# A window of two scatters and one-at-a-time gather groups in a routed feed-forward kernel

## The chip, the cores and the metric

The kernel runs on one NeuronCore of one Trainium2 chip. The metric is the device time of one execution in microseconds (us). TensorE (PE in the profile), VectorE (DVE), ScalarE (ACT), GpSimd (POOL) and SyncE (SP) each work through their own instruction list in order and meet at semaphores. Transfers are issued by SP, ACT and POOL; the indirect ones, whose row addresses lie in a tensor, are issued by POOL.

## The reference, cut to what matters

```
xn  = layernorm(x)                                 # 2 x 1024 rows of 256
att = windowed attention + depthwise taps + projection + normalisation on xn
gate: sigmoid(xn @ gate_w.T), best 2 of 4 groups, best 6 of 16 experts -> 6 weights per row
for e in 16 experts:  out += w[:, e] * ((silu(xn @ g[e].T) * (xn @ u[e].T)) @ d[e].T)
out += silu(xn @ sg.T) * (xn @ su.T) @ sd.T        # shared expert
return x + att + out
```

The routing depends on the data: each of the 2048 rows goes to 6 of the 16 experts.

## The kernel before, in words

The rows lie in SBUF as 16 columns ("tokens") of 128 partitions. After the norm, the routing and the shared expert, every routed copy of a row gets a slot in a DRAM table `xs_dram`, in which the rows of one expert fill whole tiles of 128. There are 111 tiles (`NT`).

**Scatters (lines 577 to 590).** POOL issues 96 indirect transfers, one per token and choice (16 x 6), each of 128 rows of 1088 bytes from `xrow` into `xs_dram`. Scatter n waits, at lines 581 to 583, until the scatter `FLIGHT_AHEAD` (2) before it has landed when n is under `PACED` (40), and until the one `FLIGHT` (3) before it has landed from there on. From line 584 it also waits until `(n - PACED) * 3 // 5` tiles are past their middle step on DVE (`mid_ok`).

**Tiles.** SP loads tile t from `xs_dram` into a ring of seven (line 485). Three loads wait for scatters (`READY`, line 66): tile 0 for the first 30, tile 15 for the first 54, tile 39 for all 96. SP's list is in order, so what it issues behind such a load (the stores of finished tiles at line 490, among others) stands too. PE transposes the tile (line 973), multiplies by the expert's gate and up weights (983), ACT applies silu (725), DVE forms the product (1524, the middle step, which counts `mid_ok`), PE transposes and multiplies down (999, 1006), ACT or DVE copies the result out (745, 1548), and SP stores it to `y_dram`. Between middle steps DVE carries the attention, a fixed number of its operations per tile (`attention_quota`), and after it the normalisation (lines 1562 to 1592).

**Fetches (lines 598 to 610).** The expert results come back by 96 more indirect transfers on POOL, gathers of 128 rows of 1 KB from `y_dram` into SBUF. They are put in 42 groups (`FETCHES`, line 123): 24 groups of three tokens, 6 of two, 12 of one. A group goes to one of seven places (`place_of`); `got[place]` counts 16 for each transfer that landed there, and `fetched(n)` is the number of transfers that went to group n's place up to and including group n. A group waits until enough tiles are stored (`stored`, at groups 0, 18, 24, 30 and 36: 69, 87, 99, 105 and 111 tiles) and until its place has been read (`added`); otherwise POOL issues group after group.

**Adds (line 1597).** DVE adds group n into `yacc` once it has landed. Adds 0 to 22 stand in DVE's list behind the middle step of tile 76 + 14 n // 9 (`ADD_AT`, line 125); the rest follow after the last tile. The output leaves in five chunks, each when its adds are done; the last chunk waits for add 41.

Of the kernel before, what the change touches and what calls it, by code (L numbers as in the profile page):

```python
# [48 lines left out]


LANES = 6
FLIGHT_AHEAD, FLIGHT = 2, 3
PACED = 40
YRING = 4

WINDOW_OPS = (41, 41, 41, 41)
# [73 lines left out]
def place_of(n):  # L130

    return n % FEW if n < 2 * FEW else n % PLACES


def before_at(n):


    return next((m for m in range(n - 1, -1, -1) if place_of(m) == place_of(n)), None)


def fetched(n):


    return sum(last - first for first, last, _ in (FETCHES[m] for m in range(n + 1) if place_of(m) == place_of(n)))
# [49 lines left out]
def build(nc, x, wall, wexp, consts, out):  # L194
    ctx = ExitStack()
    with ctx:
# [11 lines left out]
        def sem(name):  # L208
            return ctx.enter_context(nc.semaphore(name))
# [103 lines left out]
        got = [sem(f"got{i}") for i in range(PLACES)]  # L313
# [59 lines left out]
        def normed(engine, n):  # L373

            both = sum(m in SHARED_NORMS for m in range(n + 1))
            engine.wait_ge(xn_ok, 2 * (n + 1) - both)
            if n in SHARED_NORMS:
                engine.wait_ge(xn_odd, both)
# [136 lines left out]
        @block.gpsimd  # L515
        def _(pool):
            nc.gpsimd.memset(ident[:, :], 0.0).then_inc(gen, 1)
            nc.gpsimd.memset(mask8[:, :], 1.0).then_inc(gen, 1)
            nc.gpsimd.memset(expo[:, :], -0.5).then_inc(gen, 1)
            nc.gpsimd.memset(zrow[:, :], 0.0).then_inc(zeros, 1)  # L520
            pool.wait_ge(gen, 3)
            nc.gpsimd.affine_select(out=ident[:, :], in_=ident[:, :], compare_op=ALU.not_equal, fill=1.0, base=0,
                                    pattern=[[-1, P]], channel_multiplier=1).then_inc(masks, 1)
            nc.gpsimd.affine_select(out=mask8[:, :], in_=mask8[:, :], compare_op=ALU.is_ge, fill=0.0, base=0,
                                    pattern=[[-C, WIN]], channel_multiplier=1).then_inc(gen, 1)
            pool.wait_ge(gen, 4)
            nc.gpsimd.affine_select(out=mask8[:, :], in_=mask8[:, :], compare_op=ALU.is_ge, fill=0.0, base=C - 1,
                                    pattern=[[C, WIN]], channel_multiplier=-1).then_inc(masks, 1)

            def power(q):  # L530

                c0, c1 = XCHUNKS[q]
                pool.wait_ge(stat, q + 1)
                nc.gpsimd.tensor_tensor(rstd[:, c0:c1], mv[:, c0:c1, 1], expo[:, 0:c1 - c0], ALU.pow).then_inc(rstd_ok, 1)

                pool.wait_ge(rstd_ok, q + 1)
                nc.gpsimd.tensor_tensor(mv[:, c0:c1, 0], mv[:, c0:c1, 0], rstd[:, c0:c1], ALU.mult).then_inc(shift_ok, 1)

            def split_lo(m):

                pool.wait_ge(wsplit_hi, m + 1)
                nc.gpsimd.tensor_tensor(w_lo[:, m, :], raw[:, m, :], w_hi[:, m, :].bitcast(F32), ALU.subtract
                                        ).then_inc(wsplit_lo, 1)

            def split_hi(m):

                pool.wait_ge(raw_in[m], 16)
                nc.gpsimd.tensor_copy(w_hi[:, m, :], raw[:, m, :]).then_inc(wsplit_hi, 1)

            def lo(u):  # L550

                pool.wait_ge(ihi_ok, u + 1)
                nc.gpsimd.tensor_tensor(in_lo[:, u % SILS, :], sil[:, u % SILS, :], in_hi[:, u % 2, :].bitcast(F32), ALU.subtract
                                        ).then_inc(ilo_ok, 1)

            nc.gpsimd.memset(prod[:, 1, 0:P], 1.0).then_inc(gen, 1)
            nc.gpsimd.memset(seg[:, :], 1.0).then_inc(gen, 1)
            nc.gpsimd.iota(lane_f[:, :], [[0, 1]], base=0, channel_multiplier=1,
                           allow_small_or_imprecise_dtypes=True).then_inc(tables, 1)
            pool.wait_ge(gen, 6)  # L560
            nc.gpsimd.affine_select(out=prod[:, 1, P:2 * P], in_=prod[:, 1, 0:P], compare_op=ALU.is_ge, fill=0.0, base=-1,
                                    pattern=[[1, P]], channel_multiplier=-1).then_inc(tables, 1)
            nc.gpsimd.memset(seg[:, :].rearrange("p (c e) -> p c e", e=NE)[:, :, 0:1], 0.0).then_inc(tables, 1)
            for q in range(len(XCHUNKS)):
                power(q)
            split_lo(0)
            for m in range(1, SHARED):
                split_hi(m)
                split_lo(m)
            for u in range(LO_POOL):  # L570
                lo(u)


            pool.wait_ge(pad_zeros, 16 * NE)
            normed(pool, VISITS - 1)
            pool.wait_ge(weights_ok, 1)
            for n in range(TOK * TOP):
                c, k = divmod(n, TOP)
                if n % (4 * TOP) == 0:
                    pool.wait_ge(slots_ok, c // 4 + 1)  # L580
                landed_one = n - (FLIGHT_AHEAD if n < PACED else FLIGHT)
                if landed_one >= 0:
                    pool.wait_ge(sent[landed_one % LANES], 16 * (landed_one // LANES + 1))
                if (n - PACED) * 3 // 5 > 0:

                    pool.wait_ge(mid_ok, (n - PACED) * 3 // 5)
                o = c * KEEP + k
                nc.gpsimd.indirect_dma_start(xs_dram[0:DONE[max(d for d in DONE if d <= c)] * P, :],  # L588
                                             bass.IndirectOffsetOnAxis(slot_i[:, o:o + 1], 0), xw[:, c, :], None
                                             ).then_inc(sent[n % LANES], 16)  # L590


            def stored(c):

                for i in range(YRING):
                    pool.wait_ge(put[i], 16 * len(range(i, DONE[c], YRING)))

            for n, (first, last, k) in enumerate(FETCHES):
                if k == 0 and first in DONE:
                    stored(first)  # L600
                if before_at(n) is not None:

                    pool.wait_ge(added, before_at(n) + 1)
                elif n >= FEW:
                    pool.wait_ge(att_ok, 2 * B)
                for c in range(first, last):
                    o, there = c * KEEP + k, (c - first) * H
                    nc.gpsimd.indirect_dma_start(places[place_of(n)][:, there:there + H], None,  # L608
                                                 y_dram[0:DONE[max(d for d in DONE if d <= first)] * P, :],
                                                 bass.IndirectOffsetOnAxis(slot_i[:, o:o + 1], 0)).then_inc(got[place_of(n)], 16)  # L610
# [1107 lines left out]
```

## Time and profile before

| | us |
|---|---|
| median of 3 runs | 454.19 (453.0 to 459.58) |
| the profiled execution, its own time | 454.39 |
| its span in the trace | 452.6 |
| PE busy | 401.5 |
| DVE busy | 363.3 |
| POOL busy | 232.8 |

The profiled execution's own time is 1.8 us more than its span, and 0.2 us more than the median. Busy shares are averages over stages: scatters run from 60.7 to 209 us, tiles from about 114 to 424 us, gathers from 306.5 to 444 us.

### The profile page before, as it was taken

To read this page: it belongs to the slowest core of one execution; us is meant where nothing else is said; L and a number is where in the kernel's file an instruction comes from. 1 tells how busy PE (TensorE), PEld (TensorE's weight loads), DVE (VectorE), ACT (ScalarE), POOL (GpSimd) and SP (SyncE) were. 2 spreads that over 40 slices of the span, in tenths; PEclk is the share of its full clock that TensorE was granted. 3 is DMA by queue.
4 is the path that set the end of the run, shared out by engine and by line. 5 is a ranking of instruction groups with operands and counts; after the bars stand their busy time and mean duration, and the time that the engine had idled before them with its cause. 6 is when DMAs were issued, how large, how long until landed. Compare 5 with 4: busy or idle time off the path is not lost.

```text
span 452.6 us, 7297 instructions
## 1 busy us (share of the span) xinstructions
PE 401.5 (89%) x1989; PEld 309.3 (68%) x1989; DVE 363.3 (80%) x593; ACT 225.3 (50%) x616; POOL 232.8 (51%) x221
## 2 busy tenths in 40 slices
PE   7798999997899999998999999989989999999200
PEld 7687888886567677676776777767667777767200
DVE  2869972976499999999999999999995355479961
ACT  3654443235264444654577765675447644554200
POOL 3531146765677777773000000007787777778871
PEclk9898899999699999999999999999999999999855
DMA  7998332243556666677743333336657996665662
GB/s 172 337 412 350 137 115 96 75 138 145 175 168 198 198 211 205 194 213 205 226 121 97 99 105 109 111 89 177 186 168 205 284 237 183 179 193 164 195 174 75
DMA packets 55878, 80.55 MB, mean 178 GB/s; under 512 B 8480, under 2 KB 47264, under 8 KB 55584
## 3 DMA queue, kind: packets, MB, share of 16 engines
q1 hardware_dynamic: 44064, 52.02, 37.4%
q0 software_dynamic: 9216, 25.96, 18.9%
q10 hardware_dynamic: 2560, 2.10, 1.7%
q8 instruction: 19, 0.31, 0.3%
q14 instruction: 19, 0.16, 0.1%
HBM read 43.48 MB, written 36.57 MB: 177 GB/s over the span
## 4 chain that ended last, share of the span: by engine, by line
PE 35%; DVE 20%; DMA 18%; issue 13%; POOL 6%; SPq 3%; ACT 2%; DVEq 1%; POOLq 0%; ACTq 0%
DMA xs_dram<-xrow,slot_i 15%; PE gate L983 14%; PE ps_y L1006 10%; POOL xs_dram L588 6%; DVE qkv L1086 3%; DVE prod L1086 3%; PE ps_y L999 3%; PE up L973 3%; DVE yacc L1606 2%; DVE inter_s L1524 2%; PE misc L1033 2%; DVE sc L1086 2%; SPq L428 1%; DVE yacc L1590 1%; SPq L466 1%
## 5 line engine op out<-in xcount | busy, mean ns | idle before, releaser
L983 PE MATMUL gate<-wrec,xgT 128*128 x444 | 153.0, 468 | 3.1 <-ACT xgT L717 2.0
L588 POOL DMA_INDIRECT xs_dram<-xrow,slot_i x96 | 108.0, 1125 | 51.5 <-DMA xs_dram<-xrow,slot_i 21.4
L1006 PE MATMUL ps_y<-wrec,interT 88*128 x444 | 114.2, 379 | 0.0
L608 POOL DMA_INDIRECT gat<-y_dram,slot_i x50 | 55.9, 1118 | 112.3 <-DMA y_dram<-y_s 97.7
L983 PEld LDWEIGHTS gate<-wrec,xgT 128*128 128x128 f32 x444 | 76.6, 192 | 29.3 <-issue 5.9
L1006 PEld LDWEIGHTS ps_y<-wrec,interT 88*128 88x128 f32 x444 | 75.4, 190 | 6.4 <-issue 0.3
L1524 DVE SCALAR_TENSOR_TENSOR inter_s<-gate,xg,gate_s 128x176 f32<-128x176 f32 x111 | 43.6, 393 | 39.1 <-ACT gate_s L725 38.3
L725 ACT ACTIVATE gate_s<-gate 128x176 f32<-128x176 f32 x111 | 35.3, 318 | 72.0 <-PE ps_y L999 67.2
L745 ACT ACTIVATE y_s<-ps_y 128x256 f32<-128x256 f32 x107 | 41.1, 384 | 52.4 <-PE up L973 49.9
L999 PEld LDWEIGHTS ps_y<-ident,inter_s 128*88 128x88 f32 x222 | 26.6, 123 | 37.5 <-issue 18.9
L973 PE MATMUL up<-ident,xg 128*128 128x128 f32 x222 | 43.5, 277 | 5.5 <-DMA xg<-xs_dram 5.5
L999 PE MATMUL ps_y<-ident,inter_s 128*88 128x128 f32 x222 | 42.4, 273 | 5.0 <-DVE y_s L1548 2.8
L973 PEld LDWEIGHTS up<-ident,xg 128*128 128x128 f32 x222 | 31.5, 144 | 18.5 <-DMA xg<-xs_dram 7.0
L717 ACT ACTIVATE xgT<-up 128x256 f32<-128x256 f32 x107 | 40.5, 379 | 4.8 <-PE up L973 4.5
L732 ACT ACTIVATE interT<-ps_y 88x256 f32<-88x256 f32 x107 | 39.9, 373 | 1.1 <-PE ps_y L999 1.1
L1086 DVE TENSOR_TENSOR prod<-sc,qkv 128x1024 f32<-128x1024 f32 x32 | 38.4, 1214 | 0.1
L1086 DVE TENSOR_TENSOR sc<-sc,prod 128x1024 f32<-128x1024 f32 x28 | 34.1, 1218 | 0.2
L1086 DVE TENSOR_TENSOR prod<-qkv 128x1024 f32<-128x1024 f32 x28 | 33.6, 1216 | 0.0
L1086 DVE TENSOR_TENSOR qkv<-qkv,prod 128x1024 f32<-128x1024 f32 (+1 forms) x28 | 33.0, 1178 | 0.1
L608 POOL DMA_INDIRECT prod<-y_dram,slot_i x20 | 21.6, 1080 | 6.1 <-issue 5.2
L646 ACT ACTIVATE qkv<-misc 128x192 f32<-128x192 f32 x40 | 15.0, 439 | 18.9 <-PE misc L874 18.8
L608 POOL DMA_INDIRECT spare<-y_dram,slot_i x16 | 20.4, 1276 | 4.9 <-issue 4.3
(215 smaller groups left out, 628.1 us busy)
## 6 DMA issues: line engine op xcount, KB each, us to landing
xg<-xs_dram SPq DMA_DIRECT2D x111, 136.0 KB, 2.6
y_dram<-y_s SPq DMA_DIRECT2D x111, 128.0 KB
wrec<-wexp SPq DMA_DIRECT2D x14, 608.0 KB, 15.6
xs_dram<-zrow SPq DMA_DIRECT2D x1, 2176.0 KB, 12.6
xs_dram<-zrow SPq DMA_DIRECT2D x16, 136.0 KB, 1.8
xn_dram<-xrow SPq DMA_DIRECT2D x8, 256.0 KB, 3.4
qkv<-xn_dram SPq DMA_DIRECT2D x8, 256.0 KB, 5.2
xs_dram<-xrow,slot_i POOLq DMA_INDIRECT x96, 2.7
```

The lines of the kernel that those rows point to most:

```text
L588: nc.gpsimd.indirect_dma_start(xs_dram[0:DONE[max(d for d in DONE if d <= c)] * P, :], bass.IndirectOffsetOnAxis(slot_i[:, o:o + 1], 0), x ...
L608: nc.gpsimd.indirect_dma_start(places[place_of(n)][:, there:there + H], None, y_dram[0:DONE[max(d for d in DONE if d <= first)] * P, :], b ...
L717: nc.scalar.activation(xgT[:, t % 2, :], guB[t % 2][:, 0:H], ACT.Copy).then_inc(xt_sb, 1)
L725: nc.scalar.activation(gate_s[:, t % 2, :], guA[t % 2][:, 0:I], ACT.Silu).then_inc(gate_ok, 1)
L732: nc.scalar.activation(interT[:, t % 2, :], ps_y[0:HALF, t % 2 * 2 * H + H:(t % 2 + 1) * 2 * H], ACT.Copy).then_inc(it_sb, 1)
L745: nc.scalar.activation(y_s[:, t % YRING, :], ps_y[:, t % 2 * 2 * H:t % 2 * 2 * H + H], ACT.Copy).then_inc(y_sb, 1)
L973: last = nc.tensor.transpose(guB[t % 2][:, k * P:(k + 1) * P], xg[:, t % RING, k * P:(k + 1) * P], ident[:, :])
L983: last = nc.tensor.matmul(guA[t % 2][:, 0:2 * I], xgT[:, t % 2, k * P:(k + 1) * P], wrec[:, bass.ds(record + k * 2 * I, 2 * I)], start=(k ...
L999: last = nc.tensor.transpose(ps_y[0:HALF, o:o + P], inter_s[:, t % 2, k * HALF:(k + 1) * HALF], ident[:, :])
L1006: last = nc.tensor.matmul(ps_y[:, t % 2 * 2 * H:t % 2 * 2 * H + H], interT[:, t % 2, k * P:(k + 1) * P], wrec[0:HALF, bass.ds(record + KT ...
L1086: do(nc.vector.tensor_tensor(o, a, b, op))
L1524: nc.vector.scalar_tensor_tensor(inter_s[:, t % 2, :], guA[t % 2][:, I:2 * I], xg[:, t % RING, bass.ds(weight, 1)], gate_s[:, t % 2, :], A ...
```

## The change

`FLIGHT_AHEAD` goes, `FLIGHT` becomes 2 for all scatters, and `PACED` becomes 36, so scatter n waits for `(n - 36) * 3 // 5` middle steps, for n of 38 and more (before: `(n - 40) * 3 // 5`, for n of 42 and more). Each group of gathers but the first now waits until every transfer of the group before it has landed.

```diff
-FLIGHT_AHEAD, FLIGHT = 2, 3
-PACED = 40
+FLIGHT = 2
+PACED = 36
...
-                landed_one = n - (FLIGHT_AHEAD if n < PACED else FLIGHT)
+                landed_one = n - FLIGHT
...
                 elif n >= FEW:
                     pool.wait_ge(att_ok, 2 * B)
+                if n:
+
+                    pool.wait_ge(got[place_of(n - 1)], 16 * fetched(n - 1))
                 for c in range(first, last):
```

## Rows read from the trace of the kernel before

**Rows 1.** The page's slices: POOL, busy tenths in 40 slices.

```profile
POOL 3531146765677777773000000007787777778871
```

**Rows 2.** Chain that ended last, in order of time: start, duration, what.

```profile
60.67 2.69 DMA xs_dram<-xrow,slot_i
63.63 2.43 DMA xs_dram<-xrow,slot_i
...
149.65 2.09 DMA xg<-xs_dram
...
207.72 3.71 DMA xs_dram<-xrow,slot_i
211.58 2.13 DMA xg<-xs_dram
...
443.07 2.71 DMA prod<-y_dram,slot_i
```

**Rows 3.** What POOL waited for: us in total, times, longest.

```profile
POOL gat L608 <- DMA y_dram<-y_s: 97.7, 2, 97.3
...
POOL gat L608 <- issue: 14.3, 47, 0.3
...
POOL xs_dram L588 <- DVE inter_s L1524: 1.1, 3, 0.5
```

**Rows 4.** Timeline of POOL: first gather, third, first of groups 24 and 30, last.

```profile
306.46 1.95 POOL L608 DMA_INDIRECT gat<-y_dram,slot_i  x1 [97.34 <-DMA y_dram<-y_s]
...
309.97 0.95 POOL L608 DMA_INDIRECT gat<-y_dram,slot_i  x1 [0.30 <-issue]
...
408.42 0.94 POOL L608 DMA_INDIRECT spare<-y_dram,slot_i  x1 [0.30 <-issue]
...
427.25 0.96 POOL L608 DMA_INDIRECT gat<-y_dram,slot_i  x1 [0.30 <-issue]
...
443.07 0.94 POOL L608 DMA_INDIRECT prod<-y_dram,slot_i  x1 [0.30 <-DVE yacc L1606]
```

**Rows 5.** Line 608 in the stretches 306:347 (two rows), 347:367, 375:408, 436:446.

```profile
L608 POOL DMA_INDIRECT gat<-y_dram,slot_i x21: 945/1125/1945, 306.5 to 346.1; - x21
...
DMA to landing us min/median/max: 2.8/3.3/4.1
...
DMA to landing us min/median/max: 3.9/5.0/5.9
...
DMA to landing us min/median/max: 2.7/3.2/4.3
...
DMA to landing us min/median/max: 2.7/2.8/3.4
```

**Rows 6.** Line 588 in the stretches 60.5:99 and 126.5:209 (two rows).

```profile
L588 POOL DMA_INDIRECT xs_dram<-xrow,slot_i x25: 959/963/2475, 60.7 to 98.2; - x25
...
L588 POOL DMA_INDIRECT xs_dram<-xrow,slot_i x56: 957/996/2281, 126.6 to 207.7; - x56
...
DMA to landing us min/median/max: 2.4/2.8/4.9
```

**Rows 7.** Timeline of PE and DVE: transpose of tile 39, middle step of tile 34.

```profile
213.75 0.44 PE L973 MATMUL up<-ident,xg 128*128 128x128 f32 x2 [1.25 <-DMA xg<-xs_dram]
...
206.76 0.39 DVE L1524 SCALAR_TENSOR_TENSOR inter_s<-gate,xg,gate_s 128x176 f32<-128x176 f32 x1
```

**Rows 8.** Timeline of DVE: adds 0, 20 and 41.

```profile
319.49 0.95 DVE L1606 TENSOR_TENSOR yacc<-yacc,gat 128x768 f32<-128x768 f32 x1
...
411.31 0.95 DVE L1606 TENSOR_TENSOR yacc<-yacc,prod 128x768 f32<-128x768 f32 x1
...
445.81 0.43 DVE L1606 TENSOR_TENSOR yacc<-yacc,prod 128x256 f32<-128x256 f32 x1 [0.70 <-DMA prod<-y_dram,slot_i]
```

**Rows 9.** Gathers' stretch: length, busy PE, PEld, DVE, ACT, POOL, clock, DMA share, GB/s.

```profile
306.00:446.00 140.00, 112.87 (x557) 82.50 (x555) 100.75 (x150) 63.60 (x188) 108.61 (x96) 0.93 0.69 194
```

## The prediction

> **What bounds the kernel now.** I read the page first: POOL works in two blocks, one per kind of indirect transfer, with nothing between them [rows 1]. Then the chain of waits. It passes through POOL's transfers three times: the scatters up to the load of tile 15, the scatters up to the load of tile 39, and at the very end the last gather, landing at 443.07 + 2.71 = 445.78 [rows 2]. So both places that the change touches lie on the path. Then what POOL waited for: the gathers wait once, 97.3 us, for tiles to be stored, and after that only for "issue", 0.3 us between one instruction and the next [rows 3]. The timeline says the same: from 306.46 to 443.07 the 96 gathers stand back to back, 1.43 us apart on average with 0.30 us of gap [rows 4]. The gather stream has no slack of its own; a wait put into it moves its end by its full length.
>
> DVE seems to say otherwise: add 0 starts 6 us after its group landed (309.97 + 3.3 against 319.49) [rows 4, 5, 8]. That is slack of the adds, and the end of the stream doesn't profit from it: POOL must still issue all 96, and add 41 follows the last landing at once, at 445.81 [rows 8]. From there to the span's end, 452.6, are 6.8 us of add and output, which the change doesn't touch.
>
> **The gather waits.** Today the next group's first issue follows the last issue of a group after that issue's duration + 0.30 us. With the change it follows that transfer's landing. How long after a landing a waiting POOL issues, the scatters show: the first landed at 60.67 + 2.69 = 63.36, and the chain's next one, which waited for it, starts at 63.63, 0.27 later [rows 2]. So one boundary adds landing time + 0.27 - issue duration - 0.30, practically landing less issue. There are 41 boundaries: 24 behind groups of three, 6 behind groups of two, 11 behind groups of one.
>
> Prices [rows 5]: in the first stretch 3.3 us to landing, 1.1 of issue, 2.2 per boundary; in the crowded stretch 5.0 and about 1.0; in the third 3.2 and 0.95, 2.25; in the last, where little else runs, 2.8 and 0.95, 1.85. In the steady stream two to three gathers are under way at once (3.3 / 1.43), and within a group of three that stays so; thus 2.2 behind groups of three and two, 1.85 behind groups of one: 30 x 2.2 + 11 x 1.85 = 66 + 20 = 86 us. The crowded stretch, some five boundaries, is priced like the rest: there SP also loads `xn` back, one piece per tile (lines 502 to 508), and with slower tiles these pieces come further apart; the upper bound holds it at its full price.
>
> Two things are taken off. The issue itself is 0.95 at its shortest and 108.61 / 96 = 1.13 on average [rows 9]; the long ones stand where DVE carries the attention (median 1.125 in the first stretch [rows 5]), and DVE's 100.75 us of work in 140 spread over some 220 us, so about a third of 96 x 0.18 = 17 us goes, 6 us. And the tiles' loads and stores, stretched over the same longer time, press less on the gathers: 0.2 us on each of the 30 boundaries, 6 us, an estimate. Left: **+74 us**.
>
> Bounds: with every landing as in the last stretch and every issue at 0.95, 41 x 1.8 - 17 = +57; played gather by gather with the issue and landing times of the trace, the crowded stretch among them, +101.
>
> The Trainium skill, "DMA: Bandwidth & Descriptors", section "Anatomy of one DMA", puts a transfer issued from GpSimd at about 2.0 us plus bytes over 436 GB/s, 2.3 us for these 128 KB. By that estimate a boundary would add 1.3 us and the whole 55. No gather of this trace lands in under 2.7 [rows 5], and the measured rows are what I use.
>
> **Who waits for POOL's wait.** Behind the waiting instruction in POOL's list stand only later gathers. But DVE's adds wait for them inside the tile loop. Adds came every (411.31 - 319.49) / 20 = 4.6 us [rows 8]; a group of three will take (408.42 - 306.46) / 24 = 4.25 [rows 4] + 2.0 net = about 6.2 us. The 6 us of slack are used up after four or five groups, and then DVE stands in an add, the middle steps behind it stand, and PE with them: tiles slow to 6.2 x 9 / 14 = 4 us. That costs nothing more, since the gathers stay the later party: tile 110 is over soon after group 22 lands (306 + 9 + 23 x 6.2 = 458), and the groups that need all tiles stored come at about 495. The places don't bind either: group n needs add n - 7, long done.
>
> **The scatter window.** From scatter 40 on, the third in flight goes. Scatters 40 to 95 took (207.7 - 126.6) / 55 = 1.475 us each with three in flight; 0 to 24 took (98.2 - 60.7) / 24 = 1.56 with two, before any tile ran [rows 6]. Lower bound: 55 x 0.085 = +5 us. Upper bound: each scatter of the trace played with its own times, starting at the later of 0.30 after the issue before it and 0.27 after the landing two before it: +15 us at the 96th, of which 3 are there at the 54th. I take **+9**, between them: the stretch has tile traffic, as the upper bound assumes, but that bound carries the long landings of the last scatters (3.71 for the 96th [rows 2]), and a late scatter finds SP standing at the load of tile 39 and nothing else moving. The delay is on the path: PE already waited 1.25 us for tile 39 [rows 7], the chain shows 207.72 + 3.71 and the load at 211.58 [rows 2], and DVE has no work ahead to spend it on, since its attention operations are dealt out per tile. At tile 15, whose load also stands in the chain, PE pauses for its part of it.
>
> **The pace.** Four scatters sooner is 2.4 tiles. Scatter 95 would wait for tile 34's middle step, over at 206.76 + 0.39 = 207.15; it was issued at 207.72 [rows 2, 7]. Pacing cost 1.1 us in all before [rows 3]; with the scatters 9 us later it lies behind the window. Cost nothing; if the window cost nothing, about 1 us.
>
> **Sum.** 452.6 + 74 + 9 + 1.8 (the profiled execution's time over its span) = **537 us**. Its own time, 454.39, is 0.2 over the median, which I neglect.
>
> **The rivals.**
> - *The gathers crowd as before* (the landing stays at the trace's values, and scatters pay 15): 454 + 101 + 15 = 570. For: 3.9 to 5.9 us in the crowded stretch [rows 5]. Against: that crowd is partly the stream itself. 7%.
> - *The adds' slack hides the waits* of the groups of three and two, and only 11 x 1.85 at the end and the scatters count: 454 + 20 + 9 = 483. For: 6 us and more between landing and add. Against: POOL's 0.30 gaps. 4%.
> - *The waits pass at once* because the count is reached already (the change doing less than it says): scatters alone, 463. Against: `fetched` counts exactly the transfers in that place. 2%.
> - *Not slower:* a gather that is alone lands faster, because today's 2.7 to 5.9 us are queueing behind its neighbours. It decides at a landing of 0.95 + 0.30 - 0.27, about 1 us from issue: there the wait is free, scatters as quick lose nothing either, and the kernel takes 454. For: the spread between 2.7 and 5.9 us [rows 5]. Against: the first scatter, with no other ahead of it, took 2.69 us [rows 2]. 3%. (The Trainium skill, same page, section "Latency and other measured facts", says that a lighter load on HBM makes the fixed cost of a transfer smaller; the trace agrees in direction, 2.8 against 5.0 us, and not down to 1.)
> - Between these, 483 to 514 (landings near 1.5 us behind the issue): 3%.
>
> **How the numbers follow.** The forecast has the remaining 81%, and its bounds are 454 + 57 + 5 = 516 and 454 + 87 + 15 = 556 (87: landings cut at the first stretch's level). The range is 514 to 560. This kernel's measurement tells 2%, 9 us, from no change: faster 2%, within 3%, slower 95%.
>
> **What would show it.** Gathers: POOL's wait for "DMA gat", "spare", "sc" and "prod" near 90 us in total in 41 waits (each landing less issue, + 0.27), none before; the last gather issued near 526; the median landing at 2.8 to 3.2. Tiles: DVE waiting in line 1606 from about add 5 on, and PE's share falling there. Scatters: issue of the 96th near 217, PE's wait for tile 39 near 8 us, tile 15 some 2 us late. Wrong if the landing falls under 2.5 us, if gathers start much before 312, or if the last tile is stored after 490 and the tiles, not the gathers, set the end.

## The result

The changed kernel takes 572.24 us (median of 10 runs) against 457.14 us for the kernel before beside it: ratio 1.253, 95% interval 1.247 to 1.259. The forecast was 537 us, 514 to 560: the sign was right, the size was not, and the time lies above the range. The profiled execution has a span of 569.1 us, 116.5 more than before. Some executions of any kernel here fall in a slower state, and the ratios compare the others alone, with the kernel before timed beside each, so they can differ a little from the quotients of the medians, which are of all runs.

Where the 116.5 us went is read off the timeline of POOL and the chain of work that ended last. First, the timeline of POOL in the changed kernel (start, duration, instruction, idle time before it and what ended it): the first gather, the first of group 1, and three gathers of the groups of one.

```profile
329.54 1.95 POOL L611 DMA_INDIRECT gat<-y_dram,slot_i  x1 [97.78 <-DMA y_dram<-y_s]
...
336.58 1.73 POOL L611 DMA_INDIRECT gat<-y_dram,slot_i  x1 [2.58 <-DMA gat<-y_dram,slot_i]
...
521.08 0.94 POOL L611 DMA_INDIRECT gat<-y_dram,slot_i  x1 [2.59 <-DMA gat<-y_dram,slot_i]
524.56 0.94 POOL L611 DMA_INDIRECT spare<-y_dram,slot_i  x1 [2.54 <-DVE yacc L1609]
528.02 0.94 POOL L611 DMA_INDIRECT sc<-y_dram,slot_i  x1 [2.52 <-DVE yacc L1609]
```

Then the end of its chain (start, duration, what), in which each gather waits for the one before:

```profile
552.76 2.73 DMA sc<-y_dram,slot_i
...
556.23 2.67 DMA prod<-y_dram,slot_i
558.91 0.02 issue
558.93 0.02 POOLq L608
558.95 0.48 issue
559.43 0.22 POOLq L196
559.65 2.71 DMA prod<-y_dram,slot_i
562.35 0.02 issue
562.38 0.42 DVE yacc L1609
```

Three terms follow. The gathers begin at 329.54 instead of 306.46 [rows 4]: **+23.1**. From the first issue to the last landing, 562.35, they take 232.8 instead of 445.78 - 306.46 = 139.3 [rows 2]: **+93.5**. From there to the end are 6.8 us, as before. Instead of gaps of 0.30 us [rows 4] every first gather of a group has 2.1 to 4.1 us ahead of it. Where the profile puts the end of such a wait down to DVE's add in `yacc`, as in two lines above and in the lines left out of the chain, it names an add that ended 0.3 us before the gather; the add that this gather must wait for lies seven groups back and was long done. In the chain's last eight lines there is a second thing to see: 0.74 us lie between the landing at 558.91 and the gather at 559.65.

The gather stream taken apart, from the trace of each (96 issues, the 54 gaps inside groups, each group's landing behind the end of its last issue, and the time from a landing to the next group's first issue):

| us | before | after |
|---|---|---|
| issues | 108.6 | 101.8 |
| gaps inside groups | 16.5 | 17.0 |
| landings waited for | 1.8 (the last) | 85.1 (all 42) |
| between groups | 12.5 (41 x 0.30) | 29.0 (3 x 0.26, 38 x 0.74 to 0.77) |
| sum | 139.3 | 232.8 |

The scatters of the changed kernel, 39 to 95, by line (duration of the issue in ns, first and last start; issue to landing):

```profile
L588 POOL DMA_INDIRECT xs_dram<-xrow,slot_i x57: 954/1089/2278, 126.0 to 230.8; - x57
...
  DMA xs_dram<-xrow,slot_i: 23.4, 31
...
DMA to landing us min/median/max: 2.4/2.9/5.7
```

They end 23 us later than the 207.7 of [rows 6]; the median landing is 2.9 against 2.8. The transpose of tile 39 shows where it is paid ([rows 7] had 1.25 us of waiting there, and the prediction named 8):

```profile
235.46 0.69 PE L976 MATMUL up<-ident,xg 128*128 128x128 f32 x2 [15.75 <-DMA xg<-xs_dram]
```

### The profile page after: what moved, and what is told of

Read it like the earlier page. It is cut to its first block, busy times and chain, and to the rows that moved or that the text cites. A ratio compares the mean times of both kernels' runs of the same rounds, so it can differ in the third digit from the quotient of the medians.

```text
span 569.1 us, 7339 instructions
## 1 busy us (share of the span) xinstructions
PE 418.3 (73%) x1989; PEld 319.0 (56%) x1989; DVE 362.8 (64%) x593; ACT 225.2 (40%) x616; POOL 236.1 (41%) x221
## 4 chain that ended last, share of the span: by engine, by line
DMA 35%; issue 17%; POOL 16%; PE 15%; DVE 11%; SPq 3%; ACT 2%; DVEq 0%; POOLq 0%; ACTq 0%
DMA gat<-y_dram,slot_i 11%; DMA xs_dram<-xrow,slot_i 11%; POOL xs_dram L588 6%; PE gate L986 6%; POOL gat L611 6%; DMA prod<-y_dram,slot_i 5%; PE ps_y L1009 4%; DMA spare<-y_dram,slot_i 4%; DMA sc<-y_dram,slot_i 3%; DVE prod L1089 2%; POOL prod L611 2%; POOL spare L611 2%; DVE inter_s L1527 1%; DVE yacc L1609 1%; DVE sc L1089 1%
## 5 line engine op out<-in xcount | busy, mean ns | idle before, releaser
L986 PE MATMUL gate<-wrec,xgT 128*128 x444 | 161.0, 487 | 12.6 <-DVE inter_s L1527 10.6
L588 POOL DMA_INDIRECT xs_dram<-xrow,slot_i x96 | 118.1, 1230 | 66.3 <-DMA xs_dram<-xrow,slot_i 42.0
L1009 PE MATMUL ps_y<-wrec,interT 88*128 x444 | 120.7, 396 | 0.0
L986 PEld LDWEIGHTS gate<-wrec,xgT 128*128 128x128 f32 x444 | 80.2, 201 | 41.8 <-issue 19.9
L1009 PEld LDWEIGHTS ps_y<-wrec,interT 88*128 88x128 f32 x444 | 79.9, 201 | 7.6 <-issue 0.3
L1002 PE MATMUL ps_y<-ident,inter_s 128*88 128x128 f32 x222 | 44.7, 285 | 14.7 <-DVE inter_s L1527 11.3
L1609 DVE TENSOR_TENSOR yacc<-yacc,gat 128x768 f32<-128x768 f32 (+2 forms) x20 | 16.5, 824 | 57.5 <-DMA gat<-y_dram,slot_i 57.4
L611 POOL DMA_INDIRECT prod<-y_dram,slot_i x20 | 20.1, 1006 | 29.8 <-DVE yacc L1609 15.1
L1609 DVE TENSOR_TENSOR yacc<-yacc,prod 128x768 f32<-128x768 f32 (+2 forms) x10 | 6.9, 692 | 30.6 <-DMA prod<-y_dram,slot_i 30.6
```

Of the source, the lines that this page charges most:

```text
L986: last = nc.tensor.matmul(guA[t % 2][:, 0:2 * I], xgT[:, t % 2, k * P:(k + 1) * P], wrec[:, bass.ds(record + k * 2 * I, 2 * I)], start=(k ...
L1002: last = nc.tensor.transpose(ps_y[0:HALF, o:o + P], inter_s[:, t % 2, k * HALF:(k + 1) * HALF], ident[:, :])
L1009: last = nc.tensor.matmul(ps_y[:, t % 2 * 2 * H:t % 2 * 2 * H + H], interT[:, t % 2, k * P:(k + 1) * P], wrec[0:HALF, bass.ds(record + KT ...
```

## The experiments

**The parts alone.** Four kernels, timed together against the kernel before.

The scatters' part alone: the changed kernel without its new wait.

```diff
-                if n:
-
-                    pool.wait_ge(got[place_of(n - 1)], 16 * fetched(n - 1))
```

> The changed kernel without the new wait between gather groups: the scatter window of two and the earlier pace alone. If the scatters cost what the trace of the changed kernel shows (gathers begin 23 us later than before), the time is 20 to 23 us over the kernel before, ratio 1.045 to 1.05, and the gathers run back to back again, the last one issued 137 us after the first. By the sum on record (+9) it is 1.02. If the late start of the gathers came from elsewhere (run to run, or the group waits holding up tiles), it is under 1.01.

Measured: 477.26 us, ratio 1.042 (1.032 to 1.051). Scatters 40 to 95 are issued from 125.2 to 228.1, 1.87 us apart; the gathers begin at 327.74 and run back to back, the last at 464.37:

```profile
464.37 0.95 POOL L608 DMA_INDIRECT prod<-y_dram,slot_i  x1 [0.30 <-DVE yacc L1606]
```

The gathers' part alone: the kernel before with the new wait.

> The kernel before with the new wait between gather groups and nothing else. If the two parts simply add, it takes 92 to 95 us more than the kernel before, ratio about 1.205, with the gather stream 233 us long from first issue to last landing. By the sum on record it is +74, ratio 1.16. If the later start of the gathers in the changed kernel made them dearer or cheaper, this ratio and that of the scatters alone don't add up to 1.253.

Measured: 554.51 us, 1.205 (1.193 to 1.216); the stream is 235.7 us long. The two ratios' excesses, 0.042 + 0.205, give 1.247, the lower end of the whole change's interval: within their intervals the parts add.

The pace alone:

```diff
-                if (n - PACED) * 3 // 5 > 0:
+                if (n - 36) * 3 // 5 > 0:
...
-                    pool.wait_ge(mid_ok, (n - PACED) * 3 // 5)
+                    pool.wait_ge(mid_ok, (n - 36) * 3 // 5)
```

> The kernel before with the scatters tied to tiles from 36 instead of 40, and the window as before (two up to scatter 39, three from 40 on). If the pace doesn't bind, as the sum on record has it, the time is that of the kernel before within 1 us. Rival: the pace is a good part of the 21 us that scatters 40 to 95 lost; then it is 1.01 or more, and POOL's waits for line 1524 rise from 1 us to 5 or more.

Measured: 456.69 us, 0.998 (0.993 to 1.003), and POOL's wait for tiles is what it was in [rows 3]:

```profile
POOL xs_dram L588 <- DVE inter_s L1524: 0.9, 3, 0.3
```

So the scatters' loss is the window of two. The earlier pace costs nothing with three in flight. With two it was not timed apart, but the trace tells it: if each scatter of the changed kernel is played as in the prediction, that is, started as soon as the issue before it and the landing two before it allow (0.30 and 0.27 us after them), with its own issue and landing times and no pace at all from 40 on, the last comes only 0.4 us sooner.

**Why the window is so dear.** In the changed kernel the scatters' issues are longer on average, 1.30 us against 1.14; a suspicion was that they now begin at any point of DVE's 1.2 us operations and wait for their end, and that this makes the window dear. Two kernels that leave out most of DVE's attention operations tell whether it does (cut from the edit, which both share):

```diff
                 kwq = "p (k w q) -> p k w q"
+
+                def tt(o, a, b, op, but=0):
+                    settle()
+                    do(nc.vector.tensor_tensor(stats[:, 1, 0:4], stats[:, 2, 0:4], stats[:, 3, 0:4], op))
```

> The kernel before with most of DVE's attention operations left out: each two-input operation on 1024 columns (but the first per block and the subtraction of the maximum) becomes one on 4 columns, so the output's attention part isn't computed. DVE no longer holds up POOL's issues. Theory (an issue that begins inside a long DVE operation waits for its end): scatters 40 to 95 are issued in 0.96 to 1.0 us on average instead of 1.14, 1.26 apart, if the tiles' pace allows. Rival (the issue's length comes from something else): the mean stays at 1.1 or more.

> The same leaving out, with the scatter window of two and the earlier pace of the changed kernel, and no wait between gather groups. Theory: with DVE out of the way the issues are short here too, the landings vary less, and scatters 40 to 95 are (2.45 + 0.27) / 2 = 1.36 to 1.55 us apart, so the smaller window costs 5 to 14 us over them against three in flight, not 21. Rival (the window costs the same whatever DVE does, through landings lengthened by the tiles' transfers): 20 us or more.

Measured, one run each: 442.50 us with three in flight, 458.79 with two (and the earlier pace). Line 588 with three (from scatter 39) and with two (from scatter 40):

```profile
L588 POOL DMA_INDIRECT xs_dram<-xrow,slot_i x57: 954/960/1466, 121.6 to 195.8; - x57
...
  DMA xs_dram<-xrow,slot_i: 4.7, 8
```

```profile
L588 POOL DMA_INDIRECT xs_dram<-xrow,slot_i x56: 954/958/1515, 125.1 to 217.1; - x56
...
  DMA xs_dram<-xrow,slot_i: 29.5, 35
```

The issues are short in both, 0.98 and 0.97 us on average, so the lengthening does come from DVE. But the window still costs (217.1 - 125.1) / 55 - (195.8 - 121.6) / 56 = 1.67 - 1.325 = 0.35 us per scatter, 19 us over 55, where the suspicion had 5 to 14. So the suspicion is refuted: with DVE at work the cost is 21 to 22, and 18 to 20 against the two kernels above that keep three in flight (83.3 and 84.2 us for scatters 40 to 95 instead of 81.1). What a third scatter in flight hides is time under way. The mean landing is 2.92 us here, and two at a time allow one scatter per (2.92 + 0.27) / 2 = 1.6 us at best, while the issue alone allows 1.28.

**The 0.74 us.** In the first three groups after the first, the next issue follows the landing by 0.26 us, from group 4 on by 0.74. From there on the gather has two waits, and the trace shows the landing's semaphore in an instruction of its own ahead of it (POOLq L608 in the chain above), while the gather itself carries the adds' semaphore, which has long been reached. Exchanging the two:

```diff
+                if n:
+
+                    pool.wait_ge(got[place_of(n - 1)], 16 * fetched(n - 1))
                 if before_at(n) is not None:
...
-                if n:
-
-                    pool.wait_ge(got[place_of(n - 1)], 16 * fetched(n - 1))
```

> The changed kernel with the wait on the preceding group's landing written ahead of the wait on the adds, so that the landing's semaphore is the one that the gather itself carries and the adds' is waited for in an instruction of its own ahead of it. If the 0.74 us from a landing to the next issue (0.26 in the first three groups, which have the landing's wait alone) come from the late wait standing in an instruction of its own, they fall to about 0.27 and some 37 x 0.47 = 17 us go: ratio to the kernel before 1.215. Rival: POOL needs 0.74 because DVE's add begins in the same moment and is in its way, or because a gather after a long pause starts slowly; then nothing changes, 1.253.

Measured: 569.24 us, 1.241 (1.232 to 1.250), against 1.253 (1.247 to 1.259). The intervals overlap; the medians are 3 us apart, and the stream is 231.3 us long instead of 232.8, so most of the 17 us did not come. Yet the 0.26 did, except where a group also waits for stored tiles (0.85). Timelines of POOL and DVE around the landing of group 11, first as changed, where it landed at 410.46 (the chain's reading of the landing; DVE's add begins 0.02 later), then with the waits exchanged:

```profile
411.20 1.06 POOL L611 DMA_INDIRECT prod<-y_dram,slot_i  x1 [2.44 <-DMA sc<-y_dram,slot_i]
...
410.49 0.96 DVE L1609 TENSOR_TENSOR yacc<-yacc,sc 128x768 f32<-128x768 f32 x1 [2.05 <-DMA sc<-y_dram,slot_i]
```

```profile
413.48 1.54 POOL L611 DMA_INDIRECT prod<-y_dram,slot_i  x1 [1.96 <-DMA sc<-y_dram,slot_i]
...
413.24 0.96 DVE L1609 TENSOR_TENSOR yacc<-yacc,sc 128x768 f32<-128x768 f32 x1 [2.05 <-DMA sc<-y_dram,slot_i]
```

In the second the gather begins 0.24 after the add's begin instead of 0.71, and takes 1.54 us instead of 1.06: both end 1.8 us after the add began, 0.8 after it ended. In the whole stream the idle time ahead of first issues falls from 112.3 to 99.6 us, and the issues rise from 101.8 to 113.5. Both theories had a part of it. Cutting the adds to 4 columns, in this kernel and in the changed one, separates them:

```diff
-                nc.vector.tensor_tensor(acc, acc, places[place_of(n)][:, 0:(last - first) * H], ALU.add).then_inc(added, 1)
+                nc.vector.tensor_tensor(acc[:, 0:4], acc[:, 0:4], places[place_of(n)][:, 0:4], ALU.add).then_inc(added, 1)
```

> The kernel with the landing's wait on the gather itself, and DVE's adds cut from 256, 512 or 768 columns to 4 each, so most of the sum isn't computed. In the kernel with that wait order the next issue began 0.26 after the landing but took 1.54 us behind groups of three and 1.28 behind groups of two. Theory: that length is DVE's add, which begins in the same moment; with an add of 4 columns the first issue of a group takes 0.95, a boundary shrinks by 0.6, 0.35 and 0.06 us, the gather stream to about 214 us, ratio 1.205 to the kernel before. Rival: an issue so soon after a landing takes that long by itself; then the stream stays at 231 and the ratio at 1.24.

> The changed kernel, its order of waits, with DVE's adds cut to 4 columns as well (most of the sum isn't computed). Theory: here the wait in an instruction of its own holds the issue until 0.74 after the landing whether DVE adds or not; only the 0.11 us by which a first issue behind a group of three was longer goes: stream 229 to 231 us, ratio 1.245. So the order of waits is worth 16 us once the adds are out of the way, and 0 to 6 with them. Rival: the 0.74 was DVE's add after all; then the stream falls to 214 here too.

Measured: 564.06 us, 1.237 (1.225 to 1.250), stream 226.4; and 581.20 us, 1.266 (1.249 to 1.283), stream 241.8. Both expectations missed: the streams are some 12 us longer, the first ratio is the rival's 1.24, and the second kernel is slower than the changed one. In the first, the issues take 106.1 us, where 17 less than 113.5 were expected, so some 10 of its 12 us are issues. In part this is a new collision: in groups 19 to 23 DVE's normalisation, which used to stand behind a long add, meets the first issue (1.9 and 1.4 us there). The second has longer landings besides (117.5 us of idle time ahead of first issues instead of 112.3); why is open. So the total times don't decide between theory and rival; the single boundaries do. The difference of the two streams, 15.4 us, is close to the 16 expected. With the landing's wait on the gather and a short add (timelines of POOL and DVE):

```profile
410.26 0.94 POOL L611 DMA_INDIRECT prod<-y_dram,slot_i  x1 [2.08 <-DMA sc<-y_dram,slot_i]
...
410.03 0.16 DVE L1609 TENSOR_TENSOR yacc<-yacc,sc 128x4 f32<-128x4 f32 x1 [1.61 <-DMA sc<-y_dram,slot_i]
```

The issue is short, 0.94, as the theory has it. With the wait in an instruction ahead, in the changed kernel with short adds, the start stays at 0.74 behind the landing (424.24 here, 0.02 before the add begins):

```profile
424.97 0.94 POOL L611 DMA_INDIRECT prod<-y_dram,slot_i  x1 [4.50 <-DMA prod<-y_dram,slot_i]
...
424.26 0.16 DVE L1609 TENSOR_TENSOR yacc<-yacc,prod 128x4 f32<-128x4 f32 x1 [4.51 <-DMA prod<-y_dram,slot_i]
```

So the 0.74 comes from the separate wait, and DVE's add takes back most of what the other order wins.

**The dose.** Each group waits for the one before the preceding one:

```diff
-                if n:
+                if n > 1:
...
-                    pool.wait_ge(got[place_of(n - 1)], 16 * fetched(n - 1))
+                    pool.wait_ge(got[place_of(n - 2)], 16 * fetched(n - 2))
```

> The changed kernel, but each gather group waits for the landing of the group before the preceding one, so that two groups may be under way. The landing, 1.8 to 2.2 us behind an issue, is then mostly hidden behind the three or two issues of the group between; only the groups of one still wait, (2.72 + 0.74) / 2 = 1.73 instead of 1.25 us each, 12 x 0.5 = 6 us. With the scatters' 22: 457 + 28 = 485, ratio 1.06. Rival: what costs is the waiting instruction itself, even where its semaphore has been reached: then a good part of the 93 us stays, 1.1 or more.

Measured: 486.09 us, 1.067 (1.059 to 1.076), as expected. The first gather starts at 330.89, the last at 476.57, 146 us later instead of 230. POOL's waits in this kernel: groups that go to `gat` wait for "issue" again.

```profile
POOL gat L611 <- issue: 13.4, 44, 0.3
...
POOL gat L611 <- DVE yacc L1609: 2.8, 3, 1.3
```

A wait whose semaphore has been reached costs nothing that can be measured here: groups 1 to 10 start 0.30 us after the issue before them, as in [rows 4]. The 40 waits of this kernel lengthen the stream by 9 us, the 41 of the changed one by 93.

**The other way.** If two in flight are too few, more should help the first 40 scatters too (the edit for four; three and five are set the same way).

```diff
-FLIGHT_AHEAD, FLIGHT = 2, 3
+FLIGHT_AHEAD, FLIGHT = 4, 4
```

> The kernel before with three scatters in flight from the first one on (before: two up to scatter 39). If the window costs what it does because landings of 2.4 to 6 us vary and the issues fall into DVE's long operations, the first 40 scatters gain too: 60.7 to 125 us becomes some 5 us shorter, tile 0 starts 1 to 4 us sooner (PE is free from 109.5), and the time falls by 1 to 4 us, ratio 0.99 to 1.0. Rival: the first 40 need the smaller window because of the other transfers there, and the time rises.

> The kernel before with four scatters in flight throughout. If POOL's issue (0.96 + 0.30 at least) is the limit once the window no longer binds, this is at most 1 to 2 us faster than three throughout, and the waits for scatter landings go to zero. Rival: more transfers at once lengthen every landing and the tiles' loads, and it is no faster than the kernel before.

> The kernel before with five scatters in flight throughout. With four, the scatters came 1.42 us apart on average, against 1.26 that the issue allows at its shortest. If what is left is the issue itself, stretched by DVE, five changes nothing: ratio 0.98 as with four. If landings still hold it, it is 0.975 or less. Rival: the load on the DMA engines begins to cost the tiles, 0.985 or more.

Measured: 449.61 us, 0.989 (0.982 to 0.997), with three; 446.09, 0.981 (0.976 to 0.986), with four; 445.56, 0.976 (0.971 to 0.982), with five. All three beat the kernel before, by 1 to 2.4%. Four is 3.5 us under three in the medians, where 1 to 2 were expected, though their intervals overlap. Four and five can't be told apart, and their scatters take the same time from the first issue to the last, 137.1 and 137.0 us, against 147.1 before and 144.5 with three: with four the landings no longer hold them. With four, scatters 0 to 39 (line 588) are issued by 114.4 us; the same 40 took until 125.2 before ([rows 6] have the first 25 of them):

```profile
L588 POOL DMA_INDIRECT xs_dram<-xrow,slot_i x40: 959/963/2666, 59.6 to 114.4; - x40
...
  DMA xs_dram<-xrow,slot_i: 0.8, 2
```

and the first gather starts 8 us sooner than in [rows 4]:

```profile
298.39 1.95 POOL L608 DMA_INDIRECT gat<-y_dram,slot_i  x1 [100.77 <-DMA y_dram<-y_s]
```

## Why the prediction was wrong

- **The reading that the gather stream has no slack** held. Everything put into it came out at the end, and the adds' slack hid nothing: the end of the chain goes from gather to gather. "The adds' slack hides the waits" (483) is refuted by the gathers' part alone, 554.5.
- **Landing less issue**, 86 us less 6 for lighter traffic: 80 forecast, 85.1 - 1.8 = 83.3 measured. The issues' relief: 6 forecast, 6.8 measured. These terms were sized right to about 3 us.
- **The start after a landing** is the first step that failed. The prediction took 0.27 us for it from two scatters of the first stretch, which have one wait each, and so priced it as no dearer than the gap of 0.30 it replaces. From group 4 on the gathers have two waits and start 0.74 after the landing: 29.0 - 12.5 = +16.5 us where the sum had nothing. The code showed both waits; the row was taken from an instruction with one. Even with the landing's wait on the gather itself most of it stays, because DVE's add begins at the same landing and the issue that meets it takes 1.54 instead of 0.95; that second cost was missing too.
- **The scatter window** is the second: +9 forecast, +21.2 in the issues of scatters 40 to 95 (102.3 us instead of 81.1), 1.042 alone. The prediction took it from between a lower end of 5 and an upper of 15, and both were too low. The lower, 1.56 us each, came from a stretch whose landings average 2.68 us (scatters 0 to 23) against 3.05 in the tiles' stage; the median of 2.8 that was looked at hides the long ones, and it is the mean that two at a time wait for. The upper, each scatter played with its own times, gave 15, 6 short (3 to 5 against the other two kernels with three in flight). On the kernel with three in flight and little attention on DVE the same play gives 22, where 19 were measured. What the play held fixed and the chip did not are the issues, 1.30 us instead of 1.14, and with them the landings, which are counted from the issue's start. The changed kernel's issues put into the play give 23, its landings alone 22 or 23 as well, so what made the rest stays open. The relief by a quiet end was real, the last five scatters landed in 2.42 to 2.44, but came too late to matter. The other 1.9 of the 23.1 us lie before scatter 40 (128.5 instead of 126.6); with the scatters' part alone it starts at 125.2, so they are none of the window's.
- **The pace** at nothing held: 0.998 alone, 0.4 us in the changed kernel.
- **Tiles held up by adds, at no further cost** held, sooner than said: DVE stands 2.8 us ahead of add 3 already, where the slack was to last four or five groups. The last tile's store is issued at 486.6, and group 36, which needs it, starts at 541.9. POOL waits for stored tiles only ahead of the first gather, as in [rows 3] but for a second, short wait there:

```profile
POOL gat L611 <- DMA y_dram<-y_s: 97.8, 1, 97.8
```

- **The rival at 570** met the time by luck, not by its mechanism. It had crowded landings of 3.9 to 5.9 us; the median landing was 2.9, lower than the 3.3 of [rows 5]:

```profile
DMA to landing us min/median/max: 2.6/2.9/5.5
```

- **"A gather alone lands faster"** was refuted by the same row's other end: with one gather under way at a time the landings stay at 2.7 (the chain above), as with two to three. So was the estimate by the Trainium skill, "DMA: Bandwidth & Descriptors", section "Anatomy of one DMA", of 2.3 us for these 128 KB: 2.6 is the shortest.
- **The range** took its upper bound from landings alone, 87 and 15, and held neither the second wait nor longer issues.

What stays open, besides that rest, is why landings in the tiles' stage average 3.05 us and those of scatters 0 to 23 only 2.68. Loads and stores of tiles run beside them there, but no kernel here took these away, so that is only argued; and a single one of 6.4 us, of scatter 24, is enough to lift the first 40 to 2.90.

## What to carry to other kernels

Where a stream of transfers that an engine issues back to back ends the kernel, it has no slack, however long its consumers take to come for the data. Here a wait for the last landing added the time from the end of an issue to its landing at every boundary, and one more group in flight took nearly all of it back (146 us instead of 230). For a window, compare the mean landing divided by the number in flight with what the issue takes: it is a lower bound (1.6 us where 1.67 were measured). Where a wait per scatter can be played through with the trace's own times, trust the play, here 3 and 6 us off, over a rate from a calmer stretch, 16 off. Of several waits in front of one instruction, look which one comes last and whether it stands on the instruction itself.

## What the runs showed of the hardware that was not expected

- A wait that ends late costs POOL 0.26 us where the gather itself carries it, and 0.74 where an instruction of its own ahead of the gather does. The Trainium skill, "Perfetto Trace Analysis", section "DMA Instruction — SWDGE (GPSIMD)", has such an instruction decoded and pushed into a wait queue, where it waits for its semaphores; that a gather behind a separate wait gets there only afterwards fits the 0.48 us, though no run shows the queue.
- An issue of POOL that begins just behind the start of a DVE operation with two SBUF inputs ends about 0.8 us after that operation: 1.54 us behind an add of 768 columns, 1.28 behind 512, 1.01 behind 256, 0.94 with 4. The Trainium skill, "SBUF — State Buffer", section "Who interferes with whom", lets such an operation contend with a GpSimd instruction that reads SBUF, and the lengths behind DVE's adds agree. The same section names a DVE `tensor_tensor` as one that did not stall transfers in a probe; the indirect gathers and scatters here, which take their slots from a tile in SBUF, were held up by it.
- Issue back to back mostly keeps clear of it by itself: an issue that had to wait for an operation's end is followed by one that begins near the next end. Of the 56 scatters from 40 on, those that begin with more than 0.75 us of a two-input operation of DVE still to run are 5 before and 12 in the changed kernel, where many begin behind landings; they take 1.6 to 2.0 us.
